# Routing of the experts in six groups of sequences instead of four, with a shorter masking, in a two-layer decoder kernel

## The chip, the cores and the metric

One core of a Trainium2 chip. TensorE multiplies (PE, with its weight loads as PEld), VectorE (DVE) and ScalarE (ACT) work element by element, GpSimd (POOL) does so too and issues indirect transfers, SyncE (SP) issues the other DMAs. The metric is the device time of one execution in microseconds; less is better.

## What is computed

16 sequences of 128 tokens with 256 features pass two decoder layers, each with self attention, cross attention and a feed-forward part, and a layer norm after each. The change lies in the last part, the mixture of experts of layer 1, and in the latent cross attention ahead of it:

```python
def _grouped_topk(logits, bias):           # E = 64 experts in G = 8 groups, KG = 4, K = 6
    scores = sigmoid(logits)
    scores_b = scores + bias[None, :]
    gs = scores_b.reshape(-1, G, E // G)
    group_scores = sum(top_k(gs, 2)[0], axis=-1)
    gidx = top_k(group_scores, KG)[1]       # 4 of 8 groups stay
    tmp = where(score_mask, scores_b, -inf)
    topk_ids = top_k(tmp, K)[1]             # 6 experts of a token
    topk_w = take_along_axis(scores, topk_ids)
    return topk_w / sum(topk_w) * 2.5, topk_ids
# each expert takes its first CAP = 48 tokens: silu(x @ w_gate) * (x @ w_up) @ w_down
# plus a shared expert for all tokens; x = layernorm(x + y + shared)
```

## The kernel before

Each part of the network is a block of its own with one instruction stream per engine, written out in order. At the end of a block all engines meet at a barrier (its instructions have the line of the part's function: L1567 for the latent attention, L1887 for the first block of the experts). Within a block engines wait on semaphores; on VectorE every instruction of a dependent chain waits for the one before it (`order`).

**The latent attention** (`latent_cross_attention`) takes 16 sequences in two units each. Its loop runs over k = 0 to 37 (`LAST` is 38), each engine having its own loop. Scores of unit k are made by TensorE in iteration k, VectorE takes the negative maximum (L1820), ScalarE exponentiates (L1747), VectorE divides one iteration later (L1826), TensorE turns the result in iteration k + 2 (L1652), weighs the values and projects out in k + 3 (L1662, L1672). In every odd k from 5, VectorE adds the residual of sequence (k - 5) / 2 and normalises it: L157 (waits for the projection), the statistics to L164 (`var_ready`), a power on GpSimd (L178), and L171. TensorE's projection of the first unit of the next sequence waits for `var_ready`, since it overwrites the bank that L157 read. An iteration after the norm TensorE turns the normed sequence (L190), an iteration later multiplies it with the router (L1679), and ScalarE keeps the exponential of the logits (L1765). The last norm, of sequence 15, is in k = 35; in k = 35 and 36 TensorE also runs a few unused products (L118).

**Routing** is VectorE's work on [128 tokens, sequences of a group, 64 experts] in eight parts: 0 the sigmoids of the logits and the bias (L1495 to L1497), 1 and 2 the score of each group of experts, 3 their ranks, 4 the masking of the groups that are out (L1532 to L1536), 5 and 6 the six best, 7 the keys (`order_key`, L1551) and the weights (L1556). Before, there are four groups of four sequences, so most operations are 128 x 256 elements. `PARTS_AT` says in which iteration, after that iteration's norm, which parts are done: group 0 in k = 14 to 18, group 1 in 22 to 26, group 2 in 30 to 34. Behind the loop stand the sigmoids of sequences 12 to 14; the fourth group's other work comes after the barrier. The keys of groups 0 and 1 are turned by TensorE and searched in the loop too (`KEYS_AT`, `TOP_AT`).

SP stores each normed sequence to a table in HBM (L1485, L1486) and each group's weights as they come (`store_weights`, L1455); it ends the block by waiting for the stores' completion.

**The first block of the experts** (`mixture_of_experts`, from L1887's barrier backwards to L1567's). SP loads the weights of eight pairs of experts to places that the attention has left (L1441, L1442). TensorE does the shared expert's gate and up products in four groups of 512 tokens (L1924); behind the third it turns the keys of sequences 8 to 15 (L1930), then the fourth, then the shared down products (L1935). ScalarE takes each gate and up (L1962, L1963), and ahead of the fourth copies the turned keys (L1958); GpSimd multiplies gate and up (L1951); SP stores the shared result (L1914). VectorE does the last sigmoid and parts 1 to 7 of group 3, waits for the copied keys, searches 48 places per expert among 560 keys (L1448, L1450: six rounds of MAX8 and MATCH_REPLACE8), merges two halves, and works out row numbers (L1992 to L2003), with which the next block gathers.

Of the kernel before, what the change touches and what calls it, by code (L numbers as in the profile page):

```python
# [1359 lines left out]
class Mixture:  # L1360
# [12 lines left out]
    GROUPS = B // GB  # L1373
# [77 lines left out]

    def store_weights(self, sp, g):
# [11 lines left out]
    def prepare(self, sp, kept, attended_read):  # L1464
# [15 lines left out]
        self.store_weights(sp, self.GROUPS - 2)  # L1480
        sp.wait_ge(self.weights_stored, 16 * (self.GROUPS - 1))
# [6 lines left out]
    def sigmoids(self, dve, order, g, lo, hi):  # L1488

        nc, here = self.nc, slice(lo, hi)  # L1490
        seqs = slice(g * self.GB + lo, g * self.GB + hi)
        flat = lambda t: t.rearrange("p b e -> p (b e)")
        score, biased = self.score[:, here, :], self.biased[:, here, :]
        need(dve, self.logits_kept, g * self.GB + hi)
# [4 lines left out]
    def route(self, dve, order, g, part):  # L1499

        nc, E, G, GB, EG, BIG = self.nc, self.E, self.G, self.GB, self.EG, self.BIG
        tt, ts, tr, stt = nc.vector.tensor_tensor, nc.vector.tensor_scalar, nc.vector.tensor_reduce, nc.vector.scalar_tensor_tensor
        seqs = slice(g * GB, (g + 1) * GB)
        score, biased, work, equal, pick, pre = self.score[:], self.biased[:], self.work[:], self.equal[:], self.pick[:], self.prefix[:]
        best, count, second, group_score, group_in, total = self.best[:], self.count[:], self.second[:], self.group_score[:], self.group_in[:], self.total[:]
# [16 lines left out]
        elif part == 3:  # L1522
            gs = group_score.rearrange("p (b g) -> p b g", g=G)
            mine, others = gs.unsqueeze(3).to_broadcast([T, GB, G, G]), gs.unsqueeze(2).to_broadcast([T, GB, G, G])
            four = lambda t: t[:].rearrange("p (b g) h -> p b g h", g=G)
            order(tt(four(self.ahead), others, mine, ALU.is_gt))
            order(tt(four(self.tied), others, mine, ALU.is_equal))
            tied_b = self.tied[:].rearrange("p (b g) h -> p b (g h)", g=G)
            order(tt(tied_b, tied_b, self.lower[:].unsqueeze(1).to_broadcast([T, GB, G * G]), ALU.mult))
            order(tt(self.ahead[:], self.ahead[:], self.tied[:], ALU.add))  # L1530
        elif part == 4:
            order(tr(group_in, self.ahead[:], AX_X, ALU.add))  # L1532
            order(ts(group_in, group_in, float(self.TOPG), None, ALU.is_lt))
            order(tt(by_group(work), by_group(biased), wide(group_in, EG), ALU.mult))
            order(ts(group_in, group_in, 1.0, BIG, ALU.subtract, ALU.mult))
            order(tt(by_group(work), by_group(work), wide(group_in, EG), ALU.add))  # L1536
        elif part == 5:
# [3 lines left out]
            sixth = self.top8[:, :, self.TOPK - 1].unsqueeze(2).to_broadcast([T, GB, E])  # L1541
            order(tt(pick, work, sixth, ALU.is_gt))
            order(tt(equal, work, sixth, ALU.is_equal))
        elif part == 6:
            order(tr(self.above[:], pick, AX_X, ALU.add))
            order(nc.vector.tensor_tensor_scan(flat(pre), self.not_first[:], flat(equal), 0.0, ALU.mult, ALU.add))
            order(tt(pre, pre, wide(self.above[:], E), ALU.add))
# [11 lines left out]
def latent_cross_attention(nc, keep, io, latent, moe, inputs, attended):  # L1559
# [7 lines left out]
    with ExitStack() as ctx:  # L1567
# [27 lines left out]
                    30: (2, 0, 1), 31: (2, 2), 32: (2, 3, 4), 33: (2, 5), 34: (2, 6, 7)}  # L1595
# [218 lines left out]
        def _(dve):  # L1814
# [52 lines left out]
            moe.sigmoids(dve, order, moe.GROUPS - 1, 0, moe.GB - 1)  # L1867


def mixture_of_experts(nc, keep, io, out, moe, latent):  # L1870
# [7 lines left out]
    with ExitStack() as ctx:  # L1878
# [8 lines left out]
        with ExitStack() as inner:  # L1887
# [31 lines left out]
            def _(pe):  # L1919
# [34 lines left out]
            def _(act):  # L1954
                for g in range(4):
                    if g == 3:
# [1203 lines left out]
```

## Time and profile before

| | us |
|---|---|
| median of 3 runs | 1186.48 |
| lowest, highest | 1178.87, 1190.53 |
| the profiled execution, its own time | 1191.55 |
| its span in the profile | 1189.6 |
| TensorE busy | 1066.8 (90%) |
| VectorE busy | 847.0 (71%) |
| ScalarE busy | 580.7 (49%) |
| GpSimd busy | 266.8 (22%) |

Times in the rows are microseconds from the span's start; durations of a kind are nanoseconds where a row says "mean ns" or gives three numbers with slashes. "PEclk" is the granted clock of TensorE as a share of full speed (1.00 is 2.4 GHz, 0.50 is 1.2 GHz). Brackets at the end of a row of the timeline give the engine's idle time ahead of the instruction and what ended it.

### The profile page before, as it was taken

The page shows a single profiled execution, that of the slowest core. Times are in us where ns is not written, and L with a number is a line of the kernel's source. Part 1 is how long each engine was busy: PE and PEld are TensorE (multiplying, and loading weights), DVE is VectorE, ACT ScalarE, POOL GpSimd, SP SyncE. Part 2 cuts the span into 40 slices and gives each one's busy share as a digit, 9 for nine tenths or more (in the row PEclk, how much of TensorE's full clock was granted, in tenths as well). Part 3 has the DMA queues.
Part 4 walks back from the last instruction along what each step waited for, and adds up shares of the span by engine and source line. Part 5 has one row for each costly group of instructions (what it writes and reads, how often), then busy time and mean ns, then how long its engine had stood idle before and what let it go on. Part 6 is the DMA issues. An engine that isn't in the chain of part 4 may idle for free. (4 is left out here: it accounts for less than half of the span.)

```text
span 1189.6 us, 24242 instructions
## 1 busy us (share of the span) xinstructions
PE 1066.8 (90%) x8911; PEld 663.8 (56%) x8925; DVE 847.0 (71%) x2010; ACT 580.7 (49%) x1582; POOL 266.8 (22%) x331
## 2 busy tenths in 40 slices
PE   9799898999989989897998978899999997799956
PEld 5467665777633333354565457677777774344422
DVE  3698766999868878589885997854586878823325
ACT  2445334454246767664442336477777774322202
POOL 5201000212111111215333110410000001266742
PEclk9898788999989999999999999999999999999987
DMA  6733333000022222440000002940000002679466
GB/s 197 109 91 85 95 102 119 3 2 2 4 98 92 81 80 81 71 85 1 1 1 1 2 1 99 308 118 19 19 19 18 23 19 74 197 180 213 86 151 241
DMA packets 83040, 94.82 MB, mean 80 GB/s; under 512 B 19808, under 2 KB 66854, under 8 KB 82662
## 3 DMA queue, kind: packets, MB, share of 16 engines
q1 hardware_dynamic: 73484, 79.72, 23.6%
q0 software_dynamic: 6496, 9.57, 4.4%
q10 hardware_dynamic: 2944, 3.98, 0.9%
q8 instruction: 73, 1.20, 0.4%
q14 instruction: 43, 0.35, 0.1%
HBM read 68.65 MB, written 21.97 MB: 76 GB/s over the span
## 5 line engine op out<-in xcount | busy, mean ns | idle before, releaser
L533 DVE TENSOR_REDUCE gqa_x_slots<-banks 128x8 f32<-128x1024 f32 x64 | 78.4, 1226 | 28.9 <-PE banks L424 19.8
L490 ACT ACTIVATE gqa_expT<-banks 128x1024 f32<-128x1024 f32 x64 | 65.6, 1025 | 52.0 <-PE banks L445 52.0
L1747 ACT ACTIVATE mla_probs<-mla_scores,mla_neg_max 128x128 f32<-128x128 f32 x256 | 90.5, 386 | 0.1
L786 PE MATMUL banks<-ff_x_parts,ff_w_gate_up 128*128 128x512 bf16 x370 | 86.1, 379 | 2.4 <-PEq L63 1.7
L445 PE MATMUL banks<-gqa_x_slotsT,gqa_keys 32*128 32x512 f32 x256 | 74.0, 649 | 13.1 <-issue 5.5
L1820 DVE TENSOR_REDUCE mla_neg_max<-mla_scores 128x8 f32<-128x1024 f32 x32 | 39.2, 1225 | 63.2 <-PE mla_scores L1645 36.4
L424 PE MATMUL banks<-gqa_keys_bd,xT 32*128 32x512 f32 x256 | 73.5, 660 | 1.6 <-PEq L63 1.3
L1635 PE MATMUL mla_q_ps<-xT,mla_merged_home 128*128 128x128 f32 x512 | 62.4, 275 | 0.0
L1672 PE MATMUL mla_out_ps<-mla_merged_home,mla_attT 128*128 128x256 f32 x256 | 60.7, 380 | 0.7 <-ACT mla_attT L1761 0.7
L786 PEld LDWEIGHTS banks<-ff_x_parts,ff_w_gate_up 128*128 128x128 bf16 x384 | 37.4, 98 | 42.2 <-issue 2.4
L1635 PEld LDWEIGHTS mla_q_ps<-xT,mla_merged_home 128*128 128x128 f32 x512 | 59.7, 192 | 0.0
L2891 PEld LDWEIGHTS banks<-ttt_g_pairs,ttt_masked 128*64 128x64 f32 x1024 | 51.5, 137 | 11.5 <-issue 10.8
L1747 ACT ACTIVATION_READ_ACCUMULATOR mla_probs<-mla_scores,mla_neg_max 128x1 f32 x256 | 57.6, 225 | 0.0
L2891 PE MATMUL banks<-ttt_g_pairs,ttt_masked 128*64 128x16 f32 x1024 | 56.0, 211 | 0.0
L2183 DVE COPY moe_y<-moe_y_ps 112x256 f32<-112x256 f32 x32 | 13.6, 425 | 58.8 <-PE moe_y_ps L2112 27.8
L2072 POOL DMA_INDIRECT moe_sums<-moe_y,moe_rows_out x32 | 47.4, 1480 | 22.0 <-issue 8.3
L798 PE MATMUL banks<-ff_w_down,ff_h_parts 128*128 128x256 bf16 x384 | 46.1, 278 | 6.1 <-DVE ff_h_parts L745 6.1
L178 POOL TENSOR_TENSOR mla_n_rstd<-mla_n_var_eps,neg_half 128x1 f32<-128x1 f32 x16 | 8.8, 549 | 190.9 <-DVE mla_n_var_eps L164 190.9
L1672 PEld LDWEIGHTS mla_out_ps<-mla_merged_home,mla_attT 128*128 128x128 f32 x256 | 46.1, 190 | 6.5 <-ACT mla_attT L1761 1.6
L2933 DVE SCALAR_TENSOR_TENSOR ttt_masked<-banks,ttt_mask 128x512 f32<-128x512 f32 x64 | 43.7, 686 | 8.4 <-PE banks L2856 7.9
L445 PEld LDWEIGHTS banks<-gqa_x_slotsT,gqa_keys 32*128 32x128 f32 x256 | 21.1, 186 | 46.9 <-issue 46.9
L1279 DVE TENSOR_TENSOR bat_prod<-bat_k,ba_attended 128x128 f32<-128x128 f32 (+15 forms) x32 | 40.3, 1319 | 8.7 <-ACT bat_k L1190 4.6
(450 smaller groups left out, 2603.5 us busy)
## 6 DMA issues: line engine op xcount, KB each, us to landing
gqa_keys_bd<-in_gqa_keys_bd SPq DMA_DIRECT2D x16, 512.0 KB, 3.5
moe_w_gu<-in_moe_w_gu SPq DMA_DIRECT2D x14, 384.0 KB
moe_w_dn<-in_moe_w_down SPq DMA_DIRECT2D x24, 192.0 KB
moe_sums<-moe_zeros SPq DMA_DIRECT2D x2, 2176.0 KB, 10.4
ba_attended<-in_moe_w_gu SPq DMA_DIRECT2D x10, 384.0 KB
ttt_by_token<-ttt_g_pairs SPq DMA_DIRECT2D x4, 576.0 KB, 4.6
ttt_lanes<-ttt_by_token SPq DMA_DIRECT2D x16, 144.0 KB, 6.1
xT<-in_x_feat SPq DMA_DIRECT2D x4, 512.0 KB, 7.7
```

The source lines that it names most:

```text
L424: ins = nc.tensor.matmul(scores[:, j, :], keep["xT"][group, c, b * T:(b + 1) * T], keys_bd[b % NBUF][group, c], start=True, stop=True)
L445: ins = nc.tensor.matmul(scoresT[:, j % 2, :], keys[b % NBUF][group, c, :], x_slotsT[group, k % 2, :], start=True, stop=True)
L490: nc.scalar.activation(expT[:, k % 2, 2 * u:2 * u + 2, :], scoresT, ACT.Exp, scale=HD ** -0.5).then_inc(exp_ready, 1)
L533: nc.vector.tensor_reduce(x_slots[:, b % 2, :, c * NJ + 2 * half:c * NJ + 2 * half + 2, HD].rearrange("p g j -> p j g"), scores[:, of].rea ...
L786: ins = nc.tensor.matmul(tile[:, n % 2], w_up[:, c, k, f * P:(f + 1) * P], x_parts[:, g % 2, part, c, :], start=(c == 0 and part == 0), st ...
L798: ins = nc.tensor.matmul(down[b % 2], h_parts[:, g % 2, part, f, j * T:(j + 1) * T], w_down[:, f, :], start=(f == 0 and part == 0), stop=( ...
L1635: ins = nc.tensor.matmul(q_ps[:, i, :], to_keys[:, c, 2 * pair:2 * pair + 2, :], keep["xT"][:, c, b * T:(b + 1) * T], start=(c == 0), stop ...
L1672: ins = nc.tensor.matmul(out_ps, attT[:, k % 2, i, :], to_out[:, r * QP + i, :], start=(r == 0 and i == 0), stop=(r == UNITS - 1 and i == ...
L1747: ins = nc.scalar.activation(probs[:, k % NB, e, i, :], scores[:, k % 2, e, i, :], ACT.Exp, bias=neg_max[:, k % 2, e, i:i + 1], accum_out= ...
L2072: nc.gpsimd.indirect_dma_start(sums, bass.IndirectOffsetOnAxis(ap=rows_out[0:USED, s:s + 1], axis=0), y2[0:USED, s % 4, :], None, compute_ ...
L2891: ins = nc.tensor.matmul(by_pair[:, :, j, :], masked[:, u % NB, half, j, :], g_pairs[:, half, b].rearrange("p a (v d) -> p a v d", d=HD)[: ...
L2933: stt(masked[:, u % NB].rearrange("p n j i -> p (n j) i"), scores[:, u % NB].rearrange("p n j i -> p (n j) i"), 1.0, mask[:].unsqueeze(1). ...
```

## The change

The sixteen sequences are routed in six groups of 4, 4, 2, 2, 2 and 2. Groups 2 and 3 (sequences 8 to 11) take k = 27 to 33, group 4 (12 and 13) takes k = 35 to 37, and behind the loop stands the sigmoid of sequence 14 alone. The last group (14 and 15) is finished after the barrier. The masking takes three instructions instead of five. SP issues two stores of weights at the end of the attention and two in the experts' first block. There TensorE turns the keys of groups 2 to 4 already behind the first gate and up, ScalarE copies them ahead of its second pair, and only the last pair's keys stay behind the third gate and up. `score` and the other tiles are cut to the group's size (left out below where nothing else changes).

```diff
@@ class Mixture
     GB = 4
-    GROUPS = B // GB
+    STARTS, SIZES = (0, 4, 8, 10, 12, 14), (4, 4, 2, 2, 2, 2)
+    GROUPS = len(STARTS)
...
     def store_weights(self, sp, g):
-        lo = g * self.GB
+        seqs = self.seqs_of(g)
         sp.wait_ge(self.weights_ready, g + 1)
-        sp.dma_start(self.by_place(self.tokens)[:, lo:lo + self.GB, D:], self.weights[:, lo:lo + self.GB, :]).then_inc(self.weights_stored, 16)
+        sp.dma_start(self.by_place(self.tokens)[:, seqs, D:], self.weights[:, seqs, :]).then_inc(self.weights_stored, 16)
...
-        self.store_weights(sp, self.GROUPS - 2)
-        sp.wait_ge(self.weights_stored, 16 * (self.GROUPS - 1))
+        self.store_weights(sp, 2)
+        self.store_weights(sp, 3)
+        sp.wait_ge(self.weights_stored, 16 * 4)
...
         elif part == 4:
-            order(tr(group_in, self.ahead[:], AX_X, ALU.add))
-            order(ts(group_in, group_in, float(self.TOPG), None, ALU.is_lt))
-            order(tt(by_group(work), by_group(biased), wide(group_in, EG), ALU.mult))
-            order(ts(group_in, group_in, 1.0, BIG, ALU.subtract, ALU.mult))
-            order(tt(by_group(work), by_group(work), wide(group_in, EG), ALU.add))
+            order(tr(group_in, ahead, AX_X, ALU.add))
+            order(ts(group_in, group_in, float(self.TOPG), -BIG, ALU.is_ge, ALU.mult))
+            order(tt(by_group(work), by_group(biased), wide(group_in, EG), ALU.add))
@@ latent_cross_attention
         PARTS_AT = {14: (0, 0), 15: (0, 1, 2), 16: (0, 3, 4), 17: (0, 5, 6), 18: (0, 7),
                     22: (1, 0), 23: (1, 1, 2), 24: (1, 3, 4), 25: (1, 5, 6), 26: (1, 7),
-                    30: (2, 0, 1), 31: (2, 2), 32: (2, 3, 4), 33: (2, 5), 34: (2, 6, 7)}
+                    27: (2, 0, 1, 2), 28: (2, 3, 4), 30: (2, 5, 6, 7), 31: (3, 0, 1, 2), 32: (3, 3, 4, 5), 33: (3, 6, 7),
+                    35: (4, 0, 1, 2), 36: (4, 3, 4), 37: (4, 5, 6, 7)}
...
-            moe.sigmoids(dve, order, moe.GROUPS - 1, 0, moe.GB - 1)
+            moe.sigmoids(dve, order, moe.GROUPS - 1, 0, 1)
@@ mixture_of_experts, SP
                 for q in range(NW, HOMES):
                     load_experts(sp, q)
+                moe.store_weights(sp, moe.GROUPS - 2)
                 moe.store_weights(sp, moe.GROUPS - 1)
@@ TensorE
                 def turn_keys(k):
-                    pe.wait_ge(moe.key_ready, 2 * k // moe.GB + 1)
+                    pe.wait_ge(moe.key_ready, moe.group_of(2 * k) + 1)
+                    if k == B // 2 - 1:
+                        pe.wait_ge(moe.keys_copied, 3)
...
-                for g in range(3):
+                shared_gate_up(0)
+                for k in range(B // 4, B // 2 - 1):
+                    turn_keys(k)
+                for g in range(1, 3):
                     shared_gate_up(g)
-                for k in range(B // 4, B // 2):
-                    turn_keys(k)
+                turn_keys(B // 2 - 1)
                 shared_gate_up(3)
@@ ScalarE
                 for g in range(4):
+                    if g == 1:
+                        act.wait_ge(keyT_ready, B // 4 - 1)
+                        nc.scalar.copy(moe.keys[:, moe.CAP:moe.CAP + 3 * T], keysT[:, 0:3 * T]).then_inc(moe.keys_copied, 1)
                     if g == 3:
                         act.wait_ge(keyT_ready, B // 4)
-                        nc.scalar.copy(moe.keys[:, moe.CAP:moe.CAP + 2 * moe.GK], keysT[:]).then_inc(moe.keys_copied, 1)
+                        nc.scalar.copy(moe.keys[:, moe.CAP + 3 * T:moe.CAP + 4 * T], keysT[:, 3 * T:]).then_inc(moe.keys_copied, 1)
@@ VectorE
-                moe.sigmoids(dve, order, moe.GROUPS - 1, moe.GB - 1, moe.GB)
+                moe.sigmoids(dve, order, moe.GROUPS - 1, 1, 2)
                 for part in range(1, moe.PARTS):
                     moe.route(dve, order, moe.GROUPS - 1, part)
-                dve.wait_ge(moe.keys_copied, 3)
+                dve.wait_ge(moe.keys_copied, 4)
```

## Rows read from the trace of the kernel before

**Rows 1.** The stretches view (sum, then busy time of each engine, clock, DMA): mid-attention.

```profile
930.00:960.00 30.00, 29.96 (x228) 22.73 (x228) 23.07 (x52) 21.57 (x86) 1.89 (x4) 1.00 0.06 19
```

**Rows 2.** Whom TensorE waited for, 930 to 998: us, times, longest; the largest.

```profile
PE mla_turned L1652 <- ACT mla_probsT L1755: 2.3, 3, 0.8
```

**Rows 3.** Whom VectorE waited for, 955.3 to 991.2: us, times, longest.

```profile
DVE mla_neg_max L1820 <- issue: 4.8, 2, 3.4
DVE mla_neg_max L1820 <- PE mla_scores L1645: 1.2, 2, 0.7
```

**Rows 4.** VectorE's timeline (start, us, instruction, form, idle ahead), around the attention's barrier.

```profile
1000.07 0.42 DVE L157 TENSOR_TENSOR mla_n_total<-mla_out_ps,x_tok 128x256 f32<-128x256 f32 x1 [0.29 <-PE mla_out_ps L1672]
1002.03 0.41 DVE L171 TENSOR_SCALAR mla_n_normed<-mla_n_total,mla_n_mean_var,mla_n_rstd 128x256 f32<-128x256 f32 x1 [0.67 <-POOL mla_n_rstd L178]
1006.39 0.20 DVE L1495 TENSOR_SCALAR moe_biased<-gqa_keys_bd 128x64 f32<-128x64 f32 x1 [1.87 <-PEq L1567]
1007.46 0.42 DVE L1512 TENSOR_REDUCE moe_best<-moe_biased 128x32 f32<-128x256 f32 x1
1022.58 0.74 DVE L1448 MAX8 moe_top<-moe_keys_by_expert 128x8 f32<-128x560 f32 x1
```

**Rows 5.** SP at both barriers (first and last start), and VectorE's last instruction before the second.

```profile
L1567 SPq COMPARE_BRANCH  x1: 33/33/33, 1005.9 to 1005.9; - x1
L1887 SPq COMPARE_BRANCH  x1: 33/33/33, 1037.7 to 1037.7; - x1
1038.57 0.19 DVE L2003 TENSOR_TENSOR moe_rows_out<-moe_row_f,moe_array_of 64x32 uint32<-64x32 f32 x1
```

**Rows 6.** VectorE's instruction groups by form: count | busy us, mean ns | idle.

```profile
L1542 DVE TENSOR_TENSOR moe_pick<-moe_work,moe_top 128x256 f32<-128x256 f32 x4 | 1.7, 426 | 0.1
L1279 DVE TENSOR_TENSOR bat_prod<-bat_k,ba_attended 128x128 f32<-128x128 f32 x2 | 0.5, 290 | 4.6 <-ACT bat_k L1190 4.6
L1546 DVE TENSOR_TENSOR_SCAN moe_prefix<-moe_not_first,moe_equal 128x256 f32<-128x256 f32 x4 | 2.8, 691 | 0.1
L1539 DVE MAX8 moe_top<-moe_work 128x8 f32<-128x64 f32 x16 | 2.4, 213 | 0.1
L1519 DVE TENSOR_TENSOR moe_count<-moe_count,moe_best 128x32 f32<-128x32 f32 x4 | 0.8, 193 | 0.1
```

**Rows 7.** VectorE's timeline, two of three stretched operations in the last routing.

```profile
1011.56 1.37 DVE L1529 TENSOR_TENSOR moe_tied<-moe_tied,moe_lower 128x256 f32<-128x256 f32 x1
1021.75 0.45 DVE L1555 TENSOR_SCALAR moe_total<-moe_total 128x4 f32<-128x4 f32 x1
```

**Rows 8.** Timeline of VectorE and TensorE around the norm of sequence 14.

```profile
992.31 0.15 DVE L164 TENSOR_SCALAR mla_n_var_eps<-mla_n_mean_var 128x1 f32<-128x1 f32 x1
994.23 1.89 PE L1672 MATMUL mla_out_ps<-mla_merged_home,mla_attT 128*128 128x256 f32 x8
```

**Rows 9.** TensorE's and ScalarE's timelines in the experts' first block; ScalarE's 128-column copy by form.

```profile
1011.18 1.96 PE L1924 MATMUL moe_shared_gate<-xT,moe_ws_gu 128*96 128x512 f32 x4 [1.16 <-ACT moe_up L1963]
1020.21 0.57 ACT L1963 COPY moe_up<-moe_shared_up 96x512 f32<-96x512 f32 x1
1021.24 0.59 ACT L1958 COPY moe_keys_by_expert<-moe_keysT 128x512 f32<-128x512 f32 x1 [0.45 <-PE moe_keysT L1930]
L933 ACT COPY x_tok<-ttt_scan_acc 128x128 f32<-128x128 f32 x8 | 2.1, 259 | 5.4 <-PE ttt_scan_acc L923 5.4
```

**Rows 10.** TensorE's first products behind both barriers; stretches of 1 us with its clock.

```profile
1006.38 1.93 PE L1924 MATMUL moe_shared_gate<-xT,moe_ws_gu 128*96 128x512 f32 x4 [1.92 <-PEq L1567]
1039.08 3.73 PE L118 MATMUL moe_xgT_ps<-xT,ident 128*128 128x512 f32 x4 [2.91 <-PEq L1887]
1042.00:1043.00 1.00, 1.00 (x3) 0.22 (x3) 0.00 (x0) 0.00 (x0) 0.70 (x2) 0.67 0.37 105
1160.00:1161.00 1.00, 0.75 (x1) 0.50 (x2) 0.00 (x0) 0.00 (x0) 0.00 (x0) 0.50 1.05 375
1165.00:1166.00 1.00, 1.00 (x3) 0.26 (x2) 0.93 (x5) 0.00 (x0) 0.00 (x0) 0.73 1.02 401
```

More of the change, by code:

```diff
@@ L1450, in top_keys, with seqs_of, group_of @@
             order(nc.vector.match_replace(self.keys_left[:, r % 2, 0:width], eight, src, 0.0))
+    def seqs_of(self, g):
+        return slice(self.STARTS[g], self.STARTS[g] + self.SIZES[g])
+    def group_of(self, b):
+        return max(g for g in range(self.GROUPS) if self.STARTS[g] <= b)
     def store_weights(self, sp, g):
-        lo = g * self.GB
+        seqs = self.seqs_of(g)
         sp.wait_ge(self.weights_ready, g + 1)
-        sp.dma_start(self.by_place(self.tokens)[:, lo:lo + self.GB, D:], self.weights[:, lo:lo + self.GB, :]).then_inc(self.weights_stored, 16)
+        sp.dma_start(self.by_place(self.tokens)[:, seqs, D:], self.weights[:, seqs, :]).then_inc(self.weights_stored, 16)
     def by_place(self, rows):
@@ L1499, in route @@
     def route(self, dve, order, g, part):
-        nc, E, G, GB, EG, BIG = self.nc, self.E, self.G, self.GB, self.EG, self.BIG
+        nc, E, G, GB, EG, BIG = self.nc, self.E, self.G, self.SIZES[g], self.EG, self.BIG
         tt, ts, tr, stt = nc.vector.tensor_tensor, nc.vector.tensor_scalar, nc.vector.tensor_reduce, nc.vector.scalar_tensor_tensor
-        seqs = slice(g * GB, (g + 1) * GB)
-        score, biased, work, equal, pick, pre = self.score[:], self.biased[:], self.work[:], self.equal[:], self.pick[:], self.prefix[:]
-        best, count, second, group_score, group_in, total = self.best[:], self.count[:], self.second[:], self.group_score[:], self.group_in[:], self.total[:]
+        seqs = self.seqs_of(g)
+        score, biased, work, equal, pick, pre = (t[:, 0:GB] for t in (self.score, self.biased, self.work, self.equal, self.pick, self.prefix))
+        best, count, second, group_score, group_in = (t[:, 0:GB * G] for t in (self.best, self.count, self.second, self.group_score, self.group_in))
+        ahead, tied, above, total = self.ahead[:, 0:GB * G], self.tied[:, 0:GB * G], self.above[:, 0:GB], self.total[:, 0:GB]
         flat = lambda t: t.rearrange("p b e -> p (b e)")
@@ L1524, in route @@
             mine, others = gs.unsqueeze(3).to_broadcast([T, GB, G, G]), gs.unsqueeze(2).to_broadcast([T, GB, G, G])
[L1525 to L1528, printed above, removed]
+            four = lambda t: t.rearrange("p (b g) h -> p b g h", g=G)
+            order(tt(four(ahead), others, mine, ALU.is_gt))
+            order(tt(four(tied), others, mine, ALU.is_equal))
+            tied_b = tied.rearrange("p (b g) h -> p b (g h)", g=G)
             order(tt(tied_b, tied_b, self.lower[:].unsqueeze(1).to_broadcast([T, GB, G * G]), ALU.mult))
-            order(tt(self.ahead[:], self.ahead[:], self.tied[:], ALU.add))
+            order(tt(ahead, ahead, tied, ALU.add))
         elif part == 4:
-            order(tr(group_in, self.ahead[:], AX_X, ALU.add))
-            order(ts(group_in, group_in, float(self.TOPG), None, ALU.is_lt))
-            order(tt(by_group(work), by_group(biased), wide(group_in, EG), ALU.mult))
-            order(ts(group_in, group_in, 1.0, BIG, ALU.subtract, ALU.mult))
-            order(tt(by_group(work), by_group(work), wide(group_in, EG), ALU.add))
+            order(tr(group_in, ahead, AX_X, ALU.add))
+            order(ts(group_in, group_in, float(self.TOPG), -BIG, ALU.is_ge, ALU.mult))
+            order(tt(by_group(work), by_group(biased), wide(group_in, EG), ALU.add))
         elif part == 5:
@@ L1544, in route @@
         elif part == 6:
-            order(tr(self.above[:], pick, AX_X, ALU.add))
-            order(nc.vector.tensor_tensor_scan(flat(pre), self.not_first[:], flat(equal), 0.0, ALU.mult, ALU.add))
-            order(tt(pre, pre, wide(self.above[:], E), ALU.add))
+            order(tr(above, pick, AX_X, ALU.add))
+            order(nc.vector.tensor_tensor_scan(flat(pre), self.not_first[:, 0:GB * E], flat(equal), 0.0, ALU.mult, ALU.add))
+            order(tt(pre, pre, wide(above, E), ALU.add))
             order(stt(flat(equal), flat(pre), float(self.TOPK), flat(equal), ALU.is_le, ALU.mult))
```

6 lines of the change are left out of this document (3 added, 3 removed).

## Prediction

> **What bounds the kernel now.** I read the page first, then the busy time by windows, then the timelines around the end of the latent attention, and last who waits for whom. In the attention TensorE is the bound: in 30 us it works 29.96, VectorE 23.07 [rows 1]. TensorE's own waits from 930 to 998 are short ones on ScalarE, 2.3 us the largest sum [rows 2]; none is on VectorE. So routing that VectorE does inside the attention is free while VectorE has idle time left, and from 955.3 to 991.2 it has 4.8 + 1.2 = 6.0 us, all in front of the running maximum (L1820) [rows 3].
>
> The attention is a block of its own, with a barrier of all engines behind it. VectorE's last norm, of sequence 15, begins when TensorE lets it (L157 at 1000.07) and ends with L171 at 1002.03 + 0.41 = 1002.44. Three sigmoids follow, to 1004.52 (the next row's 1006.39 less its idle 1.87) [rows 4]. The last engine at the barrier is SP, at 1005.9 [rows 5]; work begins again at 1006.39. From there VectorE goes without a gap: one sigmoid (1.07 to 1007.46), parts 1 to 7 of the last group (to 1022.58), then the key search on all keys, to 1038.76 [rows 4, 5]. The 16.19 us from the restart to the search are what the change cuts.
>
> **The price of a pair.** A 128x256 operation takes 426 ns, a 128x128 one 290 [rows 6]: 0.135 saved where the width halves, so about 155 ns are fixed. Parts 1 to 7 took 1022.58 - 1007.46 = 15.12. In it two operations of 0.425 took 1.37 (one shown) and one of 0.17 took 0.45, each while GpSimd multiplied the shared expert's halves [rows 7]; less 0.945 x 2 + 0.28 = 2.17 that is 12.95. The shorter masking drops one wide and one narrow operation, 0.46 + 0.215 with their gaps of 0.035: 12.28. Of 128x256 operations 22 are left: 22 x 0.135 = 2.97, and the scan (691 ns) falls by between 0.135 and 0.345, I take 0.27, so 0.13 more: 9.18. Two MAX8 fewer are 0.27 (213 ns each, but the next starts before one has ended: between 0.2 and 0.43), and five narrow operations at 16 instead of 32 columns 0.08: **8.8 us** for a pair. The sigmoids were 1.07 for one sequence and 1004.52 - 1002.44 = 2.05 (less a gap) for three, so by a straight line 1.56 for two and 2.5 for four. A pair whole: 10.4; a group of four was 2.5 + 12.95 = 15.5.
>
> So two pairs cost 20.8 where four sequences cost 15.5 less the masking, 14.8. The Trainium skill, "VectorE: DVE Perf Modes", section "The TRN2 errata — SBUF-src ops pay a fixed extra latency per instruction", speaks against small tiles for that reason, and its table has 58 cycles plus one per element at 0.96 GHz. By it the 128-wide operation would be an estimated 194 ns, and the sum below about 2.3 us smaller; but it makes 327 ns of the 256-wide one, where the trace has 426, so the rows are used.
>
> **The change part by part.**
>
> *Sequences 8 to 11, as two pairs at k = 27 to 33.* By the same prices (parts 0 to 2: 4.0; 3 and 4: 2.15; 3 to 5: 3.2; 5 to 7: 4.3; 6 and 7: 3.3) VectorE gets, against before, +4.0 at k = 27, +2.15 at 28, +0.4 at 30, +2.2 at 31 and -0.5 at 32: 8.3 us by the time it turns to the norm of sequence 14. The 6.0 us of idle take most; it is 2.3 to 2.5 us late. Who waits: TensorE's output projection at 994.23 needs that norm's variance (L164, done 992.31 + 0.15 = 992.46) [rows 8]. It had 1.77 of slack, so TensorE loses 0.6 to 0.9: **+0.8**. The floor is 0; the ceiling is 2.5 if other waits (the maxima for ScalarE) have no slack. I take 0.8 because it follows from the two rows. At k = 34 VectorE has nothing now and catches up, so the norm of 15 is late by TensorE's 0.8 alone.
>
> *Sequences 12 and 13, at k = 35, 36 and 37.* This is the step that decides. In VectorE's program part 0 stands at k = 35 **behind** the norm of sequence 15, and no attention work of VectorE comes after it. So the whole pair, 10.4, and the sigmoid of sequence 14, 1.07, come after 1002.44 + 0.8 = 1003.28 in one chain: VectorE ends at 1014.75 instead of 1004.52. Its cover, up to SP's arrival at 1005.9, is about 3 us. With 0.32 from VectorE's end to the restart (1038.76 to 1039.08 at the next barrier [rows 5, 10]) the next block begins at 1015.1 instead of 1006.39: **+8.7**. SP gets one more store there, but SP is through long before VectorE. The sixteen expert loads that wait for this barrier, and TensorE, ScalarE and GpSimd, all start 8.7 later.
>
> *The last pair behind the barrier.* VectorE needs 1.07 + 8.8 = 9.9, with one or two hold-ups by GpSimd at most 11.8, where it needed 16.19. But the keys now come later than that: the transposition of keys 14 and 15 stands on TensorE behind the third gate-and-up, and ScalarE's copy behind its third pair of copies, which ends at 1020.21 + 0.57 = 1020.78, or 14.39 after the restart; the old copy at 1021.24 stood just behind it [rows 9]. One block of 128 columns takes 0.26 [rows 9], so the search begins at about 14.7 instead of 16.2: a gain of 1.5, with VectorE waiting some 3 us for the copy. The other keys' transpositions and copy fall in the 1.16 us that TensorE already waits for ScalarE after the first gate-and-up [rows 9]; they cost nothing. If that cover were gone they would cost their 0.27 to 0.6 us.
>
> *TensorE's clock.* Before, TensorE rested 1.92 us at this barrier. Now it is done by about 1005.5 and rests nearly 10. After the 2.91 us of rest at the next barrier it ran at 0.50, the 1.2 GHz level, from its start at 1039.08 to about 1042.67; after the longer rest near the end from 1160.25 to about 1165.5 [rows 10]. So gate-and-up begins at half rate for 3.6 to 5.3 us and loses 1.8 to 2.65, I take 2.2. The chain through ScalarE, GpSimd and SP moves by that: keys at 16.9 (+0.7), SP's arrival at the second barrier at 31.3 + 2.2 = 33.5 (1037.7 - 1006.39 = 31.3 before [rows 5]). With SP's 0.49 to the restart that is 34.0 against 32.69, so the block is **+1.3**; with the clock full it would be -0.9, since SP then ends last, not VectorE.
>
> *Masking, stores, key copies elsewhere* lie under TensorE's attention and cost nothing; groups 0 and 1 get 0.675 us shorter each on an engine that waits there.
>
> Sum: 8.7 + 1.3 = **+10.0 us**. The profiled execution took 1191.55 (span 1189.6 and 1.95 around it), so it would be 1201.5. That execution is 5.1 above the median of the three runs, 1186.48, which itself spreads from 1178.87 to 1190.53; from the median: **1196.5**. The stage after the second barrier moves as a whole.
>
> **The rivals.**
> 1. *The pair is hidden and the chain gets shorter.* Then the barrier stays with SP, and the block is 0.9 shorter: 1185.6, not slower. It decides if VectorE could do 8 us or more of pair 12-13 before 1002.44; for it speaks that VectorE rests 1.87 us at this barrier [rows 4], against it that this is far from 8, and the order of the program, which puts part 0 behind the last norm. Chance 0.05.
> 2. *Smaller price.* The clock is full at the restart (+8.7 - 0.9 = +7.8), or a pair's operations cost half of a four's (213 instead of 290 ns, 24 x 0.077 = 1.9 off the chain: +8.1). The wide operations and the clock [rows 6, 10] speak against both. About 1194.4. Chance 0.1.
> 3. *VectorE's lateness reaches further into the attention.* If its 8.3 us find less cover than the 6.0, because the idle time stands in front of maxima whose results ScalarE needs at once, TensorE loses up to 2.5 instead of 0.8, and the clock may take its 5.3 us: +10.0 + 1.7 + 0.45 = +12.2, up to +14 if both the norm of 14 and the exponentials wait: 1198.6 to 1200.5. For it: TensorE's stage is nearly gapless. Against: its waits name ScalarE only. Chance 0.2.
>
> **How the numbers follow.** The forecast has 0.65. A measurement of this kernel tells apart about 1%, 12 us. Slower by over 1% holds rival 3 and, as three runs spread by several us, a part of the forecast: 0.33. Faster by over 1% could come of rival 1 with luck alone: 0.03. Within 1%: 0.64. The forecast's own range is +8.5 to +12. For 8 in 10, with the runs' spread: 1188 to 1205, which reaches nearly to rival 1 and holds 2 and 3.
>
> **What would show it.** Right: L1497 and the parts of pair 12-13 stand after the last L171, VectorE's last instruction of the block is near 1014.8, every engine restarts near 1015, the clock reads 0.50 there, and in the next block VectorE waits for ScalarE's copy ahead of the first 560-wide MAX8. Wrong: parts of that pair ahead of the last norm; a restart near 1006; clock 1.00 at the restart; TensorE waits on VectorE in the attention of more than 1 us.

## The result and the profile after

The changed kernel took 1196.31 us, the median of ten runs (1186.71 to 1204.41); the kernel before, beside it, 1183.13 (ten runs, 1177.0 to 1190.53). The ratio is 1.011 with a 95% interval of 1.0079 to 1.0142, that is 9.4 to 16.8 us slower. The forecast was 10.0 us and 1196.5. The spread goes with the mean granted clock of TensorE: of the ten runs of the changed kernel the fastest (1186.71) has 0.964, the slowest (1204.41) 0.939.

The profiled execution of the changed kernel has a span of 1193.1 us against 1189.6, only 3.5 more. Spans of single executions say little here: the norm of sequence 11 starts at 951.95 after and 952.31 before, but in the other profiles below anywhere from 943.74 to 955.48, and the part behind the second restart (span less restart) is 150.5 in the profile of before and 143.2 to 147.3 in all the others. So two moments are read, each counted from the start of the norm of sequence 11 (L157), the last norm ahead of the new groups and of every edit below but the shorter masking: the first **restart** (TensorE's first shared gate, behind the attention's barrier) and the **second restart** (L118, behind the experts' first block). Before they are at 54.07 and 86.77, after at 63.17 and 96.77: +9.1 and +10.0.

VectorE's timeline of the changed kernel (start, us, instruction, form, idle ahead), from the last norm to the second barrier; it answers to [rows 4, 5]. Line numbers are up to 16 higher than before:

```profile
1002.66 0.41 DVE L171 TENSOR_SCALAR mla_n_normed<-mla_n_total,mla_n_mean_var,mla_n_rstd 128x256 f32<-128x256 f32 x1 [0.66 <-POOL mla_n_rstd L178]
1003.11 0.23 DVE L1503 TENSOR_SCALAR moe_biased<-gqa_keys_bd 128x128 f32<-128x128 f32 x1
...
1013.34 0.29 DVE L1563 TENSOR_TENSOR bat_w_qkv<-moe_work,moe_total 128x128 f32<-128x128 f32 x1
1013.55 0.19 DVE L1503 TENSOR_SCALAR moe_biased<-gqa_keys_bd 128x64 f32<-128x64 f32 x1
...
1014.36 0.23 DVE L1505 TENSOR_TENSOR moe_biased<-moe_score,moe_bias 128x64 f32<-128x64 f32 x1
1015.12 0.19 DVE L1503 TENSOR_SCALAR moe_biased<-gqa_keys_bd 128x64 f32<-128x64 f32 x1 [0.54 <-PEq L1574]
...
1022.17 1.28 DVE L1553 TENSOR_TENSOR_SCAN moe_prefix<-moe_not_first,moe_equal 128x128 f32<-128x128 f32 x1
...
1031.69 0.74 DVE L1449 MAX8 moe_top<-moe_keys_by_expert 128x8 f32<-128x560 f32 x1 [5.68 <-ACT moe_keys_by_expert L1974]
...
1047.78 0.19 DVE L2019 TENSOR_TENSOR moe_rows_out<-moe_row_f,moe_array_of 64x32 uint32<-64x32 f32 x1
```

The whole of pair 12-13, from its sigmoid at 1003.11 to its last part at 1013.34 + 0.29, stands behind the last norm without a gap, then the sigmoid of sequence 14; VectorE is through at 1014.59 and everything restarts at 1015.12. Behind the barrier it is done with the last pair early and waits 5.68 us for ScalarE's copy of the keys.

The two barriers of the changed kernel, by engine (duration, first and last start), answer to [rows 5]: VectorE now comes last at the first (SP came at 1006.7), SP at the second (VectorE's drain starts at 1047.2 and takes 0.80).

```profile
L1574 SPq COMPARE_BRANCH  x1: 33/33/33, 1006.7 to 1006.7; - x1
L1574 DVEq COMPARE_BRANCH  x1: 56/56/56, 1014.6 to 1014.6; - x1
L1895 DVEq DRAIN  x1: 797/797/797, 1047.2 to 1047.2; - x1
L1895 SPq COMPARE_BRANCH  x1: 33/33/33, 1048.3 to 1048.3; - x1
```

TensorE and ScalarE of the changed kernel answer to [rows 8 to 10]: the output projection behind the norm of 14 waits 0.66 us for its variance, the first shared gate rests 10.04 us at the barrier and then takes 3.70 (1.93 before), and the copy of the last pair's keys ends at 1031.65, just ahead of the search.

```profile
994.79 1.97 PE L1680 MATMUL mla_out_ps<-mla_merged_home,mla_attT 128*128 128x256 f32 x8 [0.66 <-DVE mla_n_var_eps L164]
1015.12 3.70 PE L1933 MATMUL moe_shared_gate<-xT,moe_ws_gu 128*96 128x512 f32 x4 [10.04 <-PEq L1574]
1018.62 2.11 PE L1933 MATMUL moe_shared_up<-xT,moe_ws_gu 128*96 128x512 f32 x4
1031.38 0.27 ACT L1974 COPY moe_keys_by_expert<-moe_keysT 128x128 f32<-128x128 f32 x1
```

Stretches of 1 us of the changed kernel (sum, busy time of PE, PEld, DVE, ACT and POOL, granted clock, DMA) show that clock. TensorE's last work of the attention ends just after 1005; the clock falls at about 1008.8 while TensorE rests, and is back at about 1019.1, 4.0 us after the restart:

```profile
1008.00:1009.00 1.00, 0.00 (x0) 0.00 (x0) 0.86 (x5) 0.00 (x0) 0.00 (x0) 0.92 0.00 0
1009.00:1010.00 1.00, 0.00 (x0) 0.00 (x0) 0.91 (x4) 0.00 (x0) 0.00 (x0) 0.50 0.00 0
1018.00:1019.00 1.00, 1.00 (x2) 0.32 (x2) 0.84 (x5) 0.00 (x0) 0.00 (x0) 0.50 0.96 172
1019.00:1020.00 1.00, 1.00 (x3) 0.33 (x2) 0.90 (x4) 0.00 (x0) 0.00 (x0) 0.96 0.97 345
```

### The profile page after: what moved, and what is told of

Same layout as the page of the kernel before. It is cut to its first block and busy times, and to the rows that moved or that the text cites. A ratio compares the mean times of both kernels' runs of the same rounds, so it can differ in the third digit from the quotient of the medians.

```text
span 1193.1 us, 24305 instructions
## 1 busy us (share of the span) xinstructions
PE 1068.6 (90%) x8911; PEld 665.0 (56%) x8925; DVE 853.0 (71%) x2066; ACT 580.1 (49%) x1583; POOL 265.8 (22%) x331
## 6 DMA issues: line engine op xcount, KB each, us to landing
moe_sums<-moe_zeros SPq DMA_DIRECT2D x2, 2176.0 KB, 10.4
```

## The experiments

All markers are in us from the start of the norm of sequence 11. "Rest" is the span less the second restart. A time without a count is that of one execution and only stands beside the markers, which carry the argument. Where kernels are alike up to a marker, their markers agree to the hundredth: the restart is at 63.17 in after, e2b and e4, and at 54.07 in before and e7. The kernel before had a median of 1185.95 beside e2b, e3, e8 and e9 (19 runs) and 1183.66 beside e6 and e7 (17 runs), and 1187.51 in the one run beside e1, e2, e4 and e5.

| kernel | restart | search | second restart | rest | time, us |
|---|---|---|---|---|---|
| before | 54.07 | 70.27 | 86.77 | 150.5 | 1183.13 (n 10) |
| after | 63.17 | 79.74 | 96.77 | 144.4 | 1196.31 (n 10) |
| e1_pair_behind | 55.23 | 78.40 | 94.92 | 145.5 | 1197.9 |
| e2_keep_warm | 70.65 | 85.26 | 102.29 | 145.0 | 1204.1 |
| e2b_keep_warm | 63.17 | 77.78 | 94.81 | 145.4 | 1189.3 |
| e3_part0_early | 61.66 | 78.82 | 95.85 | 145.1 | 1193.4 |
| e4_search_early | 63.17 | 74.57 | 96.42 | 143.2 | 1185.5 |
| e5_old_middle | 62.18 | 79.00 | 96.01 | 147.2 | 1196.3 |
| e6_all_three | 61.64 | 72.82 | 93.35 | 144.2 | 1188.83 (n 12) |
| e7_mask_alone | 54.07 | 70.02 | 86.43 | 143.9 | 1176.8 |
| e8_before_held | 61.55 | 78.94 | 95.64 | 147.3 | 1196.18 (n 8) |
| e9_no_store_wait | 52.85 | 68.80 | 85.21 | 145.2 | 1183.76 (n 12) |

The theory: what the change costs is that pair 12-13 stands behind the last norm of VectorE and ahead of a barrier of all engines, and that TensorE, resting there, comes back at half its clock. The rivals: VectorE's lateness inside the attention is a large part; the late copy of the last pair's keys is what the block loses.

**e8: hold VectorE in the kernel before.** If the theory is the whole story, the kernel before must lose the same time to operations that do nothing.

```diff
 @block.vector    # attention, behind the last norm
+            for _ in range(19):
+                order(nc.vector.tensor_tensor(moe.work[:], moe.work[:], moe.work[:], ALU.max))
             moe.sigmoids(dve, order, moe.GROUPS - 1, 0, moe.GB - 1)
```

> The kernel before with nineteen 256-wide operations of VectorE, 8.7 us with their gaps, put behind its last norm; they change no value that is used. If the change loses its time by holding the barrier and by nothing else, this kernel does the same: restart 8.7 later (62.8 from the norm of sequence 11), clock 0.50 for some 4 us behind it, second restart 10 to 11 later (96.8 to 97.8; the old late search sets the block's end only if ScalarE and SP do not), ratio about 1.008 to 1.009 to the kernel before. Rival (short tiles on VectorE or lateness inside the attention are a large part): it loses as much as the changed kernel only less that part, and the ratios differ by several tenths of a per cent.

TensorE's timeline of this kernel, its first products behind both barriers:

```profile
1014.12 3.70 PE L1926 MATMUL moe_shared_gate<-xT,moe_ws_gu 128*96 128x512 f32 x4 [9.41 <-PEq L1567]
...
1048.21 3.75 PE L118 MATMUL moe_xgT_ps<-xT,ident 128*128 128x512 f32 x4 [3.20 <-PEq L1889]
```

The ratio is 1.0095 (1.006 to 1.0129), that of the change 1.011 (1.0079 to 1.0142). The restart moved by 7.48, not 8.7: the expectation forgot the cover it should have known, since VectorE was through at 1004.5 and SP came at 1005.9 [rows 5], 1.4 us that a held VectorE fills first. The clock is 0.50 in the record from 1009 to 1019, the same four products take the same 3.70 us, and the block takes 34.09 where the kernel before took 32.69. Second restart +8.87 (the expectation had 10 to 11), of the change's +10.0. So a held barrier and a cold TensorE alone are enough for nearly all of the loss.

**e1: take the pair away from the barrier.** Parts 1 to 7 of pair 12-13 are moved behind the barrier, and the last two pairs' keys are turned and copied later, so that TensorE does not wait for them.

```diff
-                    27: (2, 0, 1, 2), 28: (2, 3, 4), 30: (2, 5, 6, 7), 31: (3, 0, 1, 2), 32: (3, 3, 4, 5), 33: (3, 6, 7),
-                    35: (4, 0, 1, 2), 36: (4, 3, 4), 37: (4, 5, 6, 7)}
+                    27: (2, 0, 1, 2), 28: (2, 3, 4), 30: (2, 5, 6, 7), 31: (3, 0, 1, 2), 32: (3, 3, 4, 5), 33: (3, 6, 7)}
...
-            moe.sigmoids(dve, order, moe.GROUPS - 1, 0, 1)
+            moe.sigmoids(dve, order, moe.GROUPS - 2, 0, 2)
...      # the keys' turns and copies; then vector, experts' first block
-                moe.sigmoids(dve, order, moe.GROUPS - 1, 1, 2)
+                for part in range(1, moe.PARTS):
+                    moe.route(dve, order, moe.GROUPS - 2, part)
+                moe.sigmoids(dve, order, moe.GROUPS - 1, 0, 2)
```

> The changed kernel, but only the sigmoids of sequences 12 and 13 stay at the end of the attention; the pair's parts 1 to 7 follow the barrier, and the last two pairs' keys are turned behind the first four shared down products. Theory (the pair holds the barrier, and TensorE's rest costs its clock): the experts' block begins near 1007.2 instead of 1015.1 (SP's arrival decides again), the clock stays 1.00 there, VectorE's chain of two pairs (8.8 + 1.56 + 8.8, a hold-up or two) brings the key search to about 1028.5 instead of 1031.7, and the gather begins near 1045, 3.5 earlier than with the change and 6 later than before. Rival (lateness of VectorE inside the attention): no more than 0.7 us of change anywhere. Rival (the late keys are the loss): the search begins where VectorE's routing ends, so also earlier, but the block's begin does not matter.

The restart came back to 55.23, 1.16 from the kernel before's, with TensorE resting 2.09 us and its clock at 1.00 there; against the expectation it read 0.50 from 1012 to about 1015.4, 3.4 us in all. That confirms what held the barrier. The second restart, however, gained only 1.85 of the 3.5 expected. VectorE's timeline of this kernel, three operations that took far longer than their like (0.29 for a 128-wide one, 0.17 for a narrow one), and a reduction (1022.10) that did not:

```profile
1017.47 1.24 DVE L1555 SCALAR_TENSOR_TENSOR moe_equal<-moe_prefix,moe_equal 128x128 f32<-128x128 f32 x1
...
1022.10 0.29 DVE L1521 TENSOR_REDUCE moe_best<-moe_biased 128x16 f32<-128x128 f32 x1
1022.41 1.06 DVE L1522 TENSOR_TENSOR moe_equal<-moe_biased,moe_best 128x128 f32<-128x128 f32 x1
...
1026.93 1.25 DVE L1542 TENSOR_SCALAR moe_group_in<-moe_group_in 128x16 f32<-128x16 f32 x1
```

Each of the three starts while GpSimd multiplies the halves of the shared expert (1017.24 to 1018.56, 1022.06 to 1023.32, 1026.89 to 1028.15). The three, and a fourth of 0.62 instead of 0.17 at the fourth multiplication, add 0.95 + 0.77 + 1.08 + 0.45 = 3.3 us to a chain that now ends the block: TensorE's last transposition waits 6.6 us for VectorE. Splitting the last four into two pairs is dear on either side of the barrier: 10.4 us ahead of it, or behind it a chain long enough to end the block 8.15 later than before.

**e2 and e2b: keep TensorE's clock.** Extra products into a tile that nobody reads any more, behind TensorE's last work of the attention: 20 calls in e2, 10 in e2b.

```diff
+            keep_busy(nc, scores[:, 0, 0].rearrange("t i n -> t (i n)"), keep["ident"][:], to_out[:, 0:2, :].rearrange("p c d -> p (c d)"), 10)
```

> The changed kernel with 20 more unused 512-column products at the end of TensorE's attention, about 8.6 us of its rest of 10.0. Theory: the block still begins at 1015.1, but the clock reads 1.00 there, the first gate-and-up takes 3.7 instead of 5.6 us, the search begins near 1029.7 instead of 1031.7, and the gather about 2 us earlier, near 1046.8 (SP's arrival, or VectorE's end if that is later). If the clock costs nothing: 1048.7 as before.

> The changed kernel with ten extra products of TensorE (into a scores tile nobody reads any more) behind its last work of the attention; by the 0.87 us that one such call took with twenty of them, 8.7 us, which ends ahead of VectorE's last operation. All markers are counted from the start of the norm of sequence 11 on VectorE. Theory (the pair behind the last norm sets the barrier, and the rest of TensorE costs the clock): the restart stays at 63.2, the clock reads 1.00 there, the first two gate-and-ups take about 1.9 us each, the block takes 31.6 to 31.8 instead of 33.6, the second restart is at 94.8 to 95.0. Rival (the clock has no part in it): block 33.6, second restart 96.8.

TensorE's timeline, e2 first, then e2b:

```profile
1007.81 17.39 PE L118 MATMUL mla_scores<-mla_merged_home,ident 128*128 128x512 f32 x40
1025.49 1.93 PE L1934 MATMUL moe_shared_gate<-xT,moe_ws_gu 128*96 128x512 f32 x4 [0.30 <-PEq L1574]
```

```profile
1000.01 8.80 PE L118 MATMUL mla_scores<-mla_merged_home,ident 128*128 128x512 f32 x20
1010.20 1.93 PE L1934 MATMUL moe_shared_gate<-xT,moe_ws_gu 128*96 128x512 f32 x4 [1.39 <-PEq L1574]
```

e2 missed its own size: each of the 20 calls is two products in the record (x40), 0.87 us a call, twice what had been reckoned, so TensorE itself held the barrier to 1025.49. Its block was still 31.64. e2b has the size right: the restart is at 63.17 to the hundredth, the first gate takes 1.93 instead of 3.70, and the block falls from 33.60 to 31.64. The cold clock therefore cost **1.96 us** of the +10.0.

**e3: part 0 ahead of the last norm.**

```diff
-                    35: (4, 0, 1, 2), 36: (4, 3, 4), 37: (4, 5, 6, 7)}
+                    34: (4, 0), 35: (4, 1, 2), 36: (4, 3, 4), 37: (4, 5, 6, 7)}
```

> The changed kernel with part 0 of pair 12-13 one step earlier, ahead of the norm of sequence 15, where VectorE waits 1.65 us for TensorE. Part 0 is about 1.5 us of the pair's 10.4. Theory: the chain behind the last norm is shorter by what the wait swallows, so the restart is at 61.6 to 61.9 instead of 63.2 from the norm of sequence 11, the second restart at 95.2 to 95.5. Rival (VectorE's lateness in the attention costs TensorE as much as it saves): the norm of 15 late by another microsecond, restart at 63.

The restart is 1.51 earlier, as expected; VectorE's wait ahead of that norm fell from 1.65 to 0.26. The second restart is only 0.92 earlier (95.85, where 95.2 to 95.5 was expected): the clock came back some 5.0 us after the restart instead of 4.0, and the block took 34.19. The 1.5 us are what this place can swallow, and the pair is 10.4.

**e4: the keys earlier.** The last pair's keys are turned ahead of the third gate-and-up, and copied ahead of ScalarE's third pair.

```diff
-                for g in range(1, 3):
-                    shared_gate_up(g)
+                shared_gate_up(1)
                 turn_keys(B // 2 - 1)
+                shared_gate_up(2)
                 shared_gate_up(3)
...
-                    if g == 3:
+                    if g == 2:
```

> The changed kernel with the last pair's keys turned ahead of the third gate-and-up, and copied ahead of ScalarE's third pair. VectorE waits 5.7 us for them with the change. Theory (the shared expert's chain through SP ends the block): the search begins near 1027.0 instead of 1031.7, yet the gather begins only 0 to 0.4 us earlier, near 1048.4. Rival (the late keys are the loss): the gather comes 4.5 us earlier, near 1044.

Whom VectorE waited for in this kernel (us, times, longest), and the stretch of 1 us in which TensorE's clock came back:

```profile
DVE moe_row_f L2008 <- PE moe_merged_ps L1958: 5.4, 1, 5.4
1010.00:1011.00 1.00, 1.00 (x3) 0.33 (x2) 0.88 (x4) 0.00 (x0) 0.00 (x0) 0.91 0.85 217
```

The search starts 5.17 earlier and the second restart 0.35. The 5.7 us that VectorE waited at the copy are now 5.4 at TensorE's last transposition, which stands behind the shared down products; SP still comes last. Even the 0.35 need not come from the keys: the clock was low for 3.3 us behind this restart (1006.91 to about 1010.2) instead of 4.0, and half of the difference is 0.35. The wait for the keys, the most striking new line of the trace, cost nothing that shows.

**e5: one group of four in the middle.** Sequences 8 to 11 as before, 12 to 15 as two pairs.

```diff
-    STARTS, SIZES = (0, 4, 8, 10, 12, 14), (4, 4, 2, 2, 2, 2)
+    STARTS, SIZES = (0, 4, 8, 12, 14), (4, 4, 4, 2, 2)
...      # SP: one store of weights fewer at the attention's end
-                    27: (2, 0, 1, 2), 28: (2, 3, 4), 30: (2, 5, 6, 7), 31: (3, 0, 1, 2), 32: (3, 3, 4, 5), 33: (3, 6, 7),
-                    35: (4, 0, 1, 2), 36: (4, 3, 4), 37: (4, 5, 6, 7)}
+                    30: (2, 0, 1), 31: (2, 2), 32: (2, 3, 4), 33: (2, 5), 34: (2, 6, 7),
+                    35: (3, 0, 1, 2), 36: (3, 3, 4), 37: (3, 5, 6, 7)}
```

> The changed kernel with sequences 8 to 11 as one group of four in iterations 30 to 34, as before; pair 12-13 stays behind the last norm. Theory: TensorE's wait of 0.66 us for the variance of sequence 14 goes, the block begins 0.5 to 0.7 earlier, near 1014.5, and the gather near 1048.1. Rival (the pairs in the middle of the attention are the cost): block and gather 5 us earlier or more.

TensorE's wait for the variance is gone, the restart 0.99 earlier (0.5 to 0.7 was expected), the second restart 0.76; TensorE still rests 10.03 us at the barrier and starts cold. So of the restart's 9.1 the lateness inside the attention is a microsecond, and the pair behind the norm is the rest.

**e6: the three repairs together.** Part 0 early, eight extra products, keys early: the edits of e3, e2b and e4.

```diff
-                    35: (4, 0, 1, 2), 36: (4, 3, 4), 37: (4, 5, 6, 7)}
+                    34: (4, 0), 35: (4, 1, 2), 36: (4, 3, 4), 37: (4, 5, 6, 7)}
...
+            keep_busy(nc, scores[:, 0, 0].rearrange("t i n -> t (i n)"), keep["ident"][:], to_out[:, 0:2, :].rearrange("p c d -> p (c d)"), 8)
...
-                for g in range(1, 3):
-                    shared_gate_up(g)
+                shared_gate_up(1)
                 turn_keys(B // 2 - 1)
+                shared_gate_up(2)
...
-                    if g == 3:
+                    if g == 2:
```

> The changed kernel with three of the earlier edits together: part 0 of pair 12-13 ahead of the norm of sequence 15, eight extra products of TensorE behind its last work of the attention, and the last pair's keys turned and copied ahead of the third gate-and-up. Counted from the norm of sequence 11. Theory (the gains are of different parts of the chain and add): restart 61.6 to 61.7, clock 1.00 there, block 31.3 to 31.8, second restart 92.9 to 93.5: 3.3 to 3.9 earlier than the changed kernel, still 6.1 to 6.7 later than the kernel before; ratio to the kernel before 1.004 to 1.007. Rival (the block's end is SP's, whose arrival hangs on something none of the edits moves): block above 33, second restart above 94.7.

TensorE's first products behind both barriers:

```profile
1014.23 1.93 PE L1934 MATMUL moe_shared_gate<-xT,moe_ws_gu 128*96 128x512 f32 x4 [1.60 <-PEq L1574]
...
1045.94 3.75 PE L118 MATMUL moe_xgT_ps<-xT,ident 128*128 128x512 f32 x4 [3.33 <-PEq L1896]
```

Restart 61.64, block 31.71, second restart 93.35: 3.42 earlier than the changed kernel and 6.58 later than the one before; ratio to before 1.0042 (1.002 to 1.0064), that is 2.4 to 7.6 us slower. The 3.42 are e3's 1.51 at the restart and e2b's 1.96 in the block (3.47); the earlier keys add nothing to them, since the block is no shorter than e2b's 31.64. What is left is the rest of the pair and the microsecond of lateness that e5 gives.

**e7 and e9: what is worth keeping.** e7 is the kernel before with the shorter masking alone. e9 has that too, and SP's wait for the stores moved from the attention's end to just ahead of the three loads that overwrite what the stores read.

```diff
-            order(ts(group_in, group_in, float(self.TOPG), None, ALU.is_lt))
-            order(tt(by_group(work), by_group(biased), wide(group_in, EG), ALU.mult))
-            order(ts(group_in, group_in, 1.0, BIG, ALU.subtract, ALU.mult))
-            order(tt(by_group(work), by_group(work), wide(group_in, EG), ALU.add))
+            order(ts(group_in, group_in, float(self.TOPG), -BIG, ALU.is_ge, ALU.mult))
+            order(tt(by_group(work), by_group(biased), wide(group_in, EG), ALU.add))
...      # e9 alone, SP: removed at the end of the attention, and here
+                    if q == HOMES - 3:
+                        sp.wait_ge(moe.weights_stored, 16 * (moe.GROUPS - 1))
+                        sp.wait_ge(moe.prepared, moe.PREPARED)
```

> The kernel before with the shorter masking alone, three instructions instead of four plus one. Of the last group, which is routed behind the barrier, one 256-wide and one 32-wide operation go: search and second restart 0.68 earlier from the norm of sequence 11 (69.6 and 86.1), restart unchanged at 54.1. Rival: another engine sets the second restart, and only the search moves.

> The kernel before with two edits: the shorter masking in all groups, and SP's wait for the routing's stores moved from the end of the attention to just ahead of the three transfers that overwrite the token tiles the stores read. SP was last at the barrier at 1005.9, VectorE through at 1004.5. If VectorE's chain sets both ends: restart 1.0 earlier from the norm of sequence 11 (53.1), the search 1.7 earlier (68.6), the second restart 1.0 to 1.7 earlier (85.1 to 85.8); ratio 0.9985 to 0.9995. Rival: SP's arrival is set by something other than that wait, and nothing moves.

VectorE's timeline of e7, the last group's routing:

```profile
1003.77 1.37 DVE L1529 TENSOR_TENSOR moe_tied<-moe_tied,moe_lower 128x256 f32<-128x256 f32 x1
...
1008.78 1.29 DVE L1544 TENSOR_TENSOR_SCAN moe_prefix<-moe_not_first,moe_equal 128x256 f32<-128x256 f32 x1
...
1013.15 1.49 DVE L1554 TENSOR_TENSOR bat_w_qkv<-moe_work,moe_total 128x256 f32<-128x256 f32 x1
```

In e7 the search came only 0.25 earlier instead of 0.68. The operations behind the masking slid forward against GpSimd's three multiplications: the second one now falls on the scan (1.29 for 0.69), the third on a wide operation (1.49 for 0.43) instead of a narrow one (0.45 for 0.17 [rows 7]). The stretches are 0.94 + 0.60 + 1.06 = 2.6 us where the prediction counted 2.17 before, and 0.68 - 0.43 is 0.25. The second restart moved with the search, by 0.34. e9 adds 1.22 at the restart, since SP is no longer last there; its second restart is 1.56 earlier than before's. Its ratio is 0.9991 (0.9964 to 1.0018): no difference that twelve runs can show. It is the only one of the timed variants that is not slower, and it has none of the change's new groups.

## Why the prediction was right

*The pair behind the last norm.* Forecast: 10.4 for the pair, VectorE through at 1014.75, restart 1015.1. Measured: 10.44 (1003.11 to 1013.55), through at 1014.59, restart 1015.12. The profiled attention happened to be 0.36 early, so counted from the norm of 11 the restart moved by 9.1 rather than 8.7: the last norm was late by 0.99 instead of 0.8, and the barrier took 0.53 from VectorE's end instead of 0.32. The price per operation came from [rows 6]: 290 ns for 128 columns, and here they took 0.28 to 0.29, the scan 0.42 and the two MAX8 0.35. The table in the Trainium skill's "VectorE: DVE Perf Modes", section "The TRN2 errata — SBUF-src ops pay a fixed extra latency per instruction", gave an estimated 194 ns for them, which is too little. The same section of the Trainium skill has (N + 151) / 0.96 ns for an fp32 tensor_tensor, by which 128 columns are an estimated 291 ns; the trace agrees with that, and the prediction didn't use it.

*The lateness in the attention.* Forecast 0.8 at L164, measured 0.66, and no other wait of TensorE on VectorE. The norm of 14 was 2.54 late (forecast 2.3 to 2.5), and VectorE had caught up before the norm of 15: it waits 1.65 us for TensorE there. e5 gives the whole of this part as 0.99 at the restart.

*The block behind the barrier.* Forecast: keys set the search at 16.9 after the restart, SP the end, 34.0 in all. Measured 16.57 and 33.60, SP last. VectorE was ready for the search at 1026.01, 10.9 after the restart, of which 0.86 is one hold-up by GpSimd (the 1.28 at 1022.17); forecast was 9.9 without one. Its wait was 5.7 instead of "some 3": the 3 was worked out for a full clock, and the cold clock adds 2 to the keys and nothing to VectorE. In e2b, with the clock full, it is 3.3.

*TensorE's clock.* Forecast 2.2 (between 1.8 and 2.65, from stretches of 3.6 to 5.3 us [rows 10]); the stretch was 4.0 us in the changed kernel and the loss 1.96, by e2b.

*The sum.* Forecast +10.0, measured +10.0 at the second restart. That the two meet is in part luck, for two misses cancel: the restart moved by 9.1 where 8.7 was forecast, and the block grew by 0.9 where 1.3 was. In the runs' terms the 9.1 are 8.1 of the pair and 1.0 of lateness (e5), and the 0.9 are 1.96 of cold clock less 1.05, since with the clock full the block takes 31.64 (e2b) where it took 32.69 before. The medians differ by 13.2, the interval reaches from 9.4 to 16.8, so 10.0 lies inside, near its low end. The other 3 are not attributed to anything: e8 has +8.9 at the marker and 11.3 by its ratio, e6 +6.6 at the marker and 5.0 by its ratio, so there is no sign that a stage behind the markers adds a constant. Medians of the kernel before from four sets of runs (the three runs of the first set are among the ten) lie between 1183.13 and 1186.48, which is of that size. That 1196.5 meets 1196.31 so closely is in part luck, since it was set on a median of before that was 3.4 higher than the one measured beside the change.

*The rivals.* That the pair is hidden fell with VectorE's timeline: all of it stands behind L171, none of it ahead. The smaller price fell with e2b (clock) and with the 0.29 us operations. Lateness reaching further fell with e5. What the prediction didn't see is in e7: the masking's 0.68 in the last group is worth 0.25, since a chain beside GpSimd is not a plain sum of its operations.

## What to carry to other kernels

Before work is moved ahead of a barrier, look where the last instruction that others need from that engine stands: whatever is put behind it is not hidden by the stage it seems to lie in but is added to the barrier, less what another engine was late by anyway (1.4 us here), and TensorE, resting there, paid again with its clock (1.96 us here). Splitting one group of four into two pairs costs 1.4 times the time (20.8 against 14.8 by the prediction's price, which the pair's 10.44 bears out) where each instruction carries some 155 ns that do not shrink; by that reckoning it is only worth it where the second half is on the path and the first half is really covered, a case that no run here shows. A long new wait in the trace is not a cost by itself: e4 took 5.2 us out of the wait for the keys and the block ended 0.35 earlier, no more than the clock's shorter low stretch gives.

## What the runs showed of the hardware

- Some operations of VectorE that start during a GpSimd multiplication end shortly behind it, by a tail that goes with their columns: 0.28 and 0.29 us for the two 256-wide ones of e7 (1005.14 and 1014.64, GpSimd's ending at 1004.86 and 1014.35), 0.15 for the two 128-wide ones of e1 (1018.71 and 1023.47 against 1018.56 and 1023.32), 0.03 for the 16-wide one (1028.18 against 1028.15); for the scan 0.28 at 128 columns (after) and 0.55 at 256 (e7). In these traces the kind decides: those that were held have two tensors as input or are a TENSOR_SCALAR or a COPY (0.66 instead of 0.18 at 1034.27 in e6), while a TENSOR_REDUCE (0.29 at 1022.10 in e1) and a MAX8 (0.74 at 1031.69 in the changed kernel, GpSimd multiplying from 1031.56 to 1032.82) kept their usual time. The other way round, GpSimd's multiplication, 1.26 us elsewhere, took 1.44 in the kernel before at 1011.21, where a two-input operation of VectorE had begun 0.11 earlier. So the length of a held operation is set by when it starts, and removing work ahead of it can give little back. The Trainium skill, "SBUF — State Buffer", section "Who interferes with whom", says that VectorE and GpSimd share a pair of ports, that the one that issues first holds it for its whole instruction while the other blocks, and that on VectorE operations with two inputs from SBUF contend for it and copies and tensor_scalar can, while tensor_reduce never does; these rows agree.
- A product of 512 float columns that the program writes once is two products in the record, 0.87 us together at full clock (40 in 17.39 us for 20 calls).
- The clock returned 4.0 us after the restart in the changed kernel, 3.3 in e4, 4.5 in e5 and about 5 in e3 and e8 (0.96 in 1019 to 1020 behind e8's restart at 1014.12). The block follows it: less half of that stretch, its 33.60, 33.25, 33.83, 34.19 and 34.09 are all 31.6, and with the clock full it is 31.64 in e2b and 31.71 in e6. So the differences between these blocks are the clock's and not the edits', and the change's second store of weights in this block costs nothing that shows, since e8 does without it. What sets the length of the stretch isn't settled by these runs. In e1 a rest of 2.09 us was followed by 1.00 at the restart (1010.71) and 0.50 from 1012, where before a rest of 1.92 [rows 10] was followed by 1.00 throughout; whether the longer rest made that difference isn't shown.
